# Weights and slots of an expert tile loaded by separate steps, larger middle groups, and a new order of all steps

### What is the reference?

```python
# layer 0: a gated linear recurrence over the tokens, then a mixture of experts
h = rglru(x)                                  # sigmoid gates, cumulative decay and sum
scores = softmax(xt @ Wr); topk_w, topk_idx = top_k(scores, 2)          # 8 experts
out = sum_k topk_w[k] * ((silu(xt @ Wg[e]) * (xt @ Wu[e])) @ Wd[e])     # e = topk_idx[k], 256 hidden
out = out + silu(x @ Sg) * (x @ Su) @ Sd                                # shared expert
# layer 1: causal attention with rotary positions, then a second mixture of experts
Q, K, V = rope(x @ Wq), rope(x @ Wk), x @ Wv
out = softmax(causal(Q K^T / sqrt(C))) V @ Wo
# 8 experts of 176 hidden in bfloat16, top 2 by sigmoid score, relu squared; shared expert in float32
```

### Which lines change?

The groups hold 2, 4, 4, 4 and 2 batches, still 99 tiles. m_load becomes two steps: m_w with the weights, behind the result of tile j - 4, and m_xs with the slots, behind the transposed copy of tile j - 4. The two start-up steps are cut into smaller ones, and the clearing of the slot memories writes pieces of 736 elements where it wrote 128; the second clearing is issued behind the last weight load. The ORDER of every engine is new; in the new list of SyncE up to seven m_xs stand ahead of the m_store of their tile, where four m_load did. Before the first m_xt, TensorE's list had 4 a_xt, 3 s_up0, 4 s_up1 and 2 s_down, and now has 5, 5, 4 and 4.

```diff
-GROUP = (2, 3, 4, 4, 3)
+GROUP = (2, 4, 4, 4, 2)
...
-        clear = sb("clear", [P, P])
+        clear = sb("clear", [P, MAX_TILES * SUB * P // 8])
...
             def w_clear(k):
                 sp.wait_ge(clear_set, 1)
-                n = MAX_TILES * SUB
-                sp.dma_start(xs_dram[k].rearrange("(n p) d -> p n d", p=P), clear[:].unsqueeze(1).to_broadcast([P, n, P])
-                             ).then_inc(xs_cleared[k], 16)
+                n = MAX_TILES * SUB * P
+                sp.dma_start(xs_dram[k].rearrange("(p n) d -> p (n d)", p=P).rearrange("p (k n) -> p k n", k=8),
+                             clear[:].unsqueeze(1).to_broadcast([P, 8, n // 8])).then_inc(xs_cleared[k], 16)
...
-            def m_load(j):
+            def m_w(j):
                 g, r = TILE_GROUP[j], j % W_RING
                 i = j - TILE0[g]
                 sp.wait_ge(y_tile_done, upto(y_tile_done, j - W_RING, 1))
...
                 sp.dma_start(w_tile[:, r], weights[:, bass.ds(W_EXPERT + EXPERT + e * EXPERT, EXPERT)]
                              ).then_inc(w_tile_in[r], 16)
+
+            def m_xs(j):
+                g, r = TILE_GROUP[j], j % W_RING
+                i = j - TILE0[g]
                 sp.wait_ge(xg_done, upto(xg_done, j - W_RING, 1))
                 sp.wait_ge(scattered[g % 2], scattered_by(g))
                 sp.dma_start(xs_tile[:, r], xs_dram[g % 2][i * SLOTS:(i + 1) * SLOTS].rearrange("(n p) d -> p n d", p=P)
```

SyncE's list from its start, before and after:

```diff
-        w_first a_load a_load w_rest w_clear w_clear a_load a_load a_load r_store s_store r_store t_load s_store
-        t_load m_load m_load m_load m_load a_load r_store a_load m_store m_load a_load m_store m_load m_store m_load
+        a_load w_head a_load w_shared w_attn w_clear w_16 w_16 w_16 w_16 w_clear a_load a_load s_store s_store
+        r_store a_load t_load m_w m_w m_w m_w a_load s_store r_store a_load t_load s_store a_load m_xs m_xs m_xs m_xs
+        r_store m_xs m_xs m_xs a_load m_w m_store m_w m_store m_xs m_xs a_load m_w m_store m_xs a_load m_w m_w
```

More of the change, by code:

```diff
@@ L63 @@
[L63 to L72, removed]
@@ new lines @@
+        r_up.34 s_down.2 a_xt.6 a_logits.7 s_up0.15 m_xt.3 m_xt.0 m_xt.4 r_up.26 m_up.71 m_up.30 m_down.4 m_down.5
+        m_up.26 m_xt.7 m_xt.3 m_up.10 m_down.4 m_up.52 m_xt.7 a_xt.3 s_up1.64 m_down.1 m_down.5 m_up.70 m_xt.3
+        a_logits.2 m_up.64 m_down.1 m_down.5 m_xt.7 m_xt.3 m_xt.2 s_down.6 m_up.04 m_up.15 m_up.73 r_up.26 s_up0.01
+        m_down.7 m_down.2 m_down.4 m_xt.6 m_xt.0 m_up.53 m_xt.7 a_xt.2 m_up.46 m_up.01 a_logits.7 m_down.2 m_down.5
+        m_down.4 m_xt.0 m_xt.3 m_up.61 s_up1.27 m_down.5 m_up.40 s_down.3 r_up.62 m_down.1 s_up0.75 s_up1.40
@@ new lines @@
+        g_count.3 a_xt.6 s_down.2 a_logits.1 s_up0.74 s_up1.50 r_up.63 t_st.2 a_xt.1 a_logits.7 s_up1.54 b_xt.6
+        s_down.3 b_v.21 b_q.7 b_qs.0 b_k.6 b_ks.3 b_su0.7 b_gt.2 b_su1.1 t_st.7 r_up.06 b_sd.2 b_s1.3 b_s02.1 b_s3.7
+        s_up0.06 a_xt.0 a_logits.5 b_u0.0 b_u1.3 b_ur0.1 b_u2.7 b_u3.0 b_ur1.3 b_pt0.5 b_pt1.1 b_pt2.5 b_d0 b_pv.7
+        b_d1 c_u4.1 c_u5.5 c_ur2.0 c_u6.3 c_u7.7 c_ur3.1 b_xt.5 c_d2 s_up1.03 c_d3 b_v.71 b_q.5 b_qs.6 b_k.4 b_ks.2
+        c_out.7 b_su0.1 b_su1.1 b_gt.7 m_xt.5 m_xt.1 b_sd.6 m_up.74 b_s1.5 b_s02.1 b_s3.2 m_xt.7 s_down.7 g_count.7
@@ new lines @@
+        b_u0.5 b_u1.1 b_ur0.4 b_u2.2 b_u3.5 b_ur1.1 b_pt0.4 b_pt1.2 b_pt2.5 b_d0 b_d1 b_pv.4 c_u4.1 c_u5.2 c_ur2.5
+        c_u6.4 c_u7.7 c_ur3.1 m_down.2 m_xt.2 m_up.25 c_d2 c_d3 m_up.47 c_out.1 m_down.2 m_down.6 m_up.54 m_xt.7
+        m_xt.1 m_up.26 m_down.5 m_down.7 m_up.41 m_xt.2 m_xt.6 m_up.57 m_down.4 m_down.2 m_up.16 m_xt.5 m_xt.7
+        m_up.42 m_down.1 m_down.5 m_up.67 m_xt.4 m_xt.2 m_up.15 m_down.6 m_down.4 m_up.72 m_xt.1 r_up.56 m_down.4
+        m_up.71 m_xt.2 m_xt.5 m_up.64 a_xt.7 m_down.2 m_down.5 a_logits.6 m_up.14 s_up0.72 m_xt.5 m_xt.6 s_up1.17
@@ new lines @@
+        m_down.0 s_down.5 m_up.64 m_up.23 m_down.0 m_down.5 m_xt.6 m_xt.4 m_up.23 m_up.05 m_down.6 m_down.4 r_up.23
+        m_xt.0 m_xt.5 s_up0.64 m_up.23 m_up.05 a_xt.6 m_down.1 a_logits.2 s_down.3 m_xt.4 m_xt.6 s_up1.17 m_down.2
+        m_up.03 m_up.46 m_down.5 m_down.2 m_xt.0 m_xt.3 m_up.46 m_up.52 m_down.0 m_down.3 r_up.46 m_xt.5 s_up0.20
+        m_up.34 m_xt.6 m_xt.5 m_up.21 a_xt.3 m_down.6 a_logits.5 s_down.4 m_up.03 m_xt.7 r_up.65 m_down.2 t_st.4
+        m_down.0 m_up.17 m_xt.6 m_xt.5 m_up.23 m_down.4 m_down.0 m_up.16 m_xt.5 s_up0.27 b_xt.3 a_xt.4 b_v.01 b_q.5
@@ new lines @@
+        b_qs.6 b_k.3 b_ks.4 b_su0.5 b_su1.6 a_logits.0 b_gt.1 m_down.2 b_sd.5 b_s1.3 b_s02.6 b_s3.4 m_up.10 s_up1.27
+        m_xt.1 m_down.2 s_down.0 b_u0.7 b_u1.3 b_ur0.6 b_u2.4 t_st.7 m_xt.3 m_xt.2 m_up.01 m_up.32 m_up.03 g_count.0
+        b_pt0.6 b_pt1.4 b_pt2.6 b_d0 b_u3.4 b_ur1.6 b_pv.1 c_u4.7 c_u5.4 c_ur2.6 b_d1 c_u6.1 m_down.7 c_u7.4 c_ur3.6
+        c_d2 m_xt.1 r_up.46 c_d3 b_xt.7 m_down.1 b_v.42 b_q.6 b_qs.3 b_k.5 c_out.7 b_ks.1 b_su0.4 b_su1.2 b_gt.4
+        a_xt.7 m_down.6 b_sd.2 a_logits.3 b_s1.4 b_s02.5 b_s3.7 m_up.61 m_xt.3 m_xt.6 m_up.36 b_u0.4 b_u1.5 b_ur0.1
@@ new lines @@
+        b_u2.7 b_u3.4 b_ur1.5 m_down.3 b_pt0.1 b_pt1.7 b_d0 b_pt2.4 m_up.17 b_d1 b_pv.4 c_u4.5 c_u5.3 c_ur2.1 c_u6.6
+        c_u7.7 c_ur3.4 m_down.5 m_down.3 c_d2 s_up0.16 c_d3 s_up1.74 t_st.5 m_xt.3 m_xt.1 m_up.27 c_out.0 m_up.31
+        s_down.2 m_xt.6 r_up.03 m_up.45 m_down.2 m_down.6 m_xt.0 m_xt.7 m_up.31 a_xt.4 b_xt.2 a_logits.6 b_v.07 b_q.5
+        b_qs.4 b_k.2 b_ks.3 b_gt.0 b_su0.7 b_su1.6 m_down.5 m_up.04 b_s1.7 b_s02.2 b_s3.3 b_sd.6 m_down.1 m_xt.5
+        s_up0.01 b_u0.7 b_u1.2 b_ur0.3 b_u2.7 b_u3.2 b_ur1.5 b_pt0.0 b_pt1.4 b_pt2.3 b_d0 m_down.7 b_pv.0 b_d1 c_u4.4
@@ new lines @@
+        c_u5.3 c_ur2.2 c_u6.5 c_u7.7 c_ur3.0 m_up.14 s_up1.31 t_st.3 m_xt.2 c_d2 m_xt.5 r_up.70 c_d3 m_down.2
+        s_down.5 m_up.41 c_out.7 m_up.30 m_xt.6 s_up0.25 m_up.43 b_xt.6 m_down.7 b_v.10 b_q.4 b_qs.6 b_k.7 b_ks.3
+        b_gt.2 b_su0.5 b_su1.1 m_down.0 m_down.4 b_s1.6 b_s02.2 b_s3.7 b_sd.5 m_xt.3 m_xt.1 m_up.04 m_up.31 b_u0.0
+        b_u1.6 b_ur0.4 b_u2.2 b_u3.7 b_ur1.0 m_down.6 b_pt0.3 b_pt1.4 b_pt2.1 b_d0 b_pv.2 b_d1 c_u4.3 c_u5.4 c_ur2.1
+        c_u6.7 c_u7.0 c_ur3.6 m_down.2 s_up1.34 c_d2 m_xt.2 t_st.1 c_d3 s_down.7 m_up.06 m_xt.3 m_xt.2 m_up.45
@@ new lines @@
+        c_out.1 m_down.7 m_up.03 m_xt.2 r_up.64 b_xt.7 m_down.1 m_down.0 b_v.25 b_q.3 b_qs.6 b_k.4 b_ks.7 b_su0.1
+        b_su1.0 b_gt.2 m_up.51 b_sd.3 m_xt.6 m_xt.0 b_s1.4 b_s02.7 b_s3.2 m_down.5 m_up.16 m_up.05 m_xt.1 t_st.0
+        b_u0.4 b_u1.7 b_ur0.6 b_u2.2 b_u3.5 b_ur1.4 b_pt0.7 b_pt1.1 b_pt2.6 b_d0 b_pv.7 b_d1 c_u4.1 c_u5.6 c_ur2.2
+        c_u6.5 c_u7.4 c_ur3.7 m_down.1 m_down.0 m_up.61 m_xt.0 m_xt.6 g_count.2 m_up.50 c_d2 c_d3 m_down.6 b_xt.4
+        c_out.1 b_v.75 b_q.3 b_qs.6 b_k.4 b_ks.0 b_su0.1 b_su1.7 m_down.5 m_up.21 b_gt.7 b_sd.5 m_xt.2 m_xt.3
@@ new lines @@
+        m_down.6 m_up.74 b_s1.0 b_s02.2 b_s3.1 m_down.3 m_up.67 m_xt.4 t_st.3 m_xt.6 b_u0.0 b_u1.2 b_ur0.7 b_u2.1
+        b_u3.3 b_ur1.0 m_down.2 m_up.46 b_pt0.2 b_pt1.4 b_pt2.2 m_down.6 b_d0 b_pv.7 b_d1 c_u4.4 c_u5.2 c_ur2.1
+        c_u6.3 c_u7.0 c_ur3.6 m_up.74 c_d2 c_d3 m_xt.2 b_xt.1 m_up.30 c_out.6 b_v.75 b_q.2 b_qs.1 b_k.4 b_ks.3
+        b_su0.7 b_gt.5 b_su1.6 m_down.2 m_xt.7 m_xt.1 b_sd.4 b_s1.5 b_s02.3 b_s3.6 m_down.0 m_up.27 m_up.10 b_u0.2
+        b_u1.5 b_ur0.3 b_u2.7 b_u3.6 b_ur1.2 m_down.5 b_pt0.1 b_pt1.3 b_pt2.0 b_d0 b_pv.7 b_d1 c_u4.1 c_u5.3 c_ur2.0
@@ new lines @@
+        c_u6.6 c_u7.2 c_ur3.5 m_down.7 c_d2 m_xt.1 m_xt.3 t_st.0 c_d3 m_up.62 m_up.57 m_xt.1 c_out.3 m_down.0 m_up.46
+        b_xt.5 m_down.1 b_v.23 b_q.7 b_qs.0 b_k.4 b_ks.6 b_gt.5 b_su0.1 b_su1.2 m_down.3 m_xt.7 m_xt.0 b_s1.5 b_s02.4
+        b_s3.1 b_sd.6 m_up.23 m_up.70 b_u0.2 b_u1.5 b_ur0.4 b_u2.3 b_u3.1 b_ur1.2 m_down.5 b_pt0.7 b_pt1.4 b_pt2.0
+        b_d0 b_pv.3 b_d1 c_u4.7 c_u5.4 c_ur2.0 c_u6.1 c_u7.2 c_ur3.5 m_down.3 c_d2 m_xt.7 m_xt.4 m_xt.0 c_d3 m_up.12
+        c_out.5 m_up.37 m_down.4 m_down.0 m_up.61 m_xt.2 m_xt.5 m_down.3 m_up.74 m_up.06 t_st.2 m_down.1 m_xt.5
@@ new lines @@
+        m_xt.3 m_up.70 m_up.42 m_down.1 m_down.5 b_xt.3 m_down.7 b_v.64 b_q.0 b_qs.1 b_k.2 b_ks.5 b_gt.3 b_su0.7
+        b_su1.6 m_xt.4 m_xt.0 m_xt.1 t_st.3 b_sd.2 b_s1.7 b_s02.5 b_s3.6 m_up.43 m_up.01 m_up.40 b_u0.7 b_u1.5
+        b_ur0.3 b_u2.6 b_u3.1 b_ur1.7 m_down.5 b_pt0.4 b_pt1.3 b_pt2.0 b_d0 b_pv.6 b_d1 c_u4.4 c_u5.3 c_ur2.0 c_u6.1
+        c_u7.7 c_ur3.5 m_down.6 m_down.4 c_d2 b_xt.3 c_d3 b_v.01 b_q.7 b_qs.5 c_out.6 b_k.4 b_ks.3 b_su0.2 b_gt.0
+        b_su1.1 m_xt.6 m_xt.7 m_xt.2 t_st.5 b_sd.0 b_s1.4 b_s02.1 b_s3.3 m_up.67 m_up.25 m_up.62 b_u0.6 b_u1.4
@@ new lines @@
+        b_ur0.1 b_u2.7 b_u3.5 b_ur1.3 b_pt0.6 b_pt1.4 b_pt2.1 b_d0 b_pv.6 b_d1 m_down.4 m_down.1 c_u4.7 c_u5.5
+        c_ur2.3 c_u6.6 c_u7.2 c_ur3.4 m_down.1 c_d2 m_xt.7 b_xt.5 c_d3 m_up.36 b_v.24 c_out.1 m_down.7 b_q.5 b_qs.0
+        b_k.3 b_gt.2 b_ks.6 b_su0.4 b_su1.1 t_st.7 b_sd.5 b_s1.0 b_s02.2 b_s3.3 b_u0.6 b_u1.4 b_ur0.1 b_u2.7 b_u3.0
```

(100 more changed lines are left out.)

240 lines of the change are left out of this document (49 added, 191 removed).

### What does the profiler show before the change?

How to read it: one execution, slowest core, us unless ns; L and a number is a source line. 1 busy time by engine, 2 the same in 40 slices (tenths; PEclk the granted TensorE clock), 3 DMA queues, 4 the chain that set the end, 5 groups by cost and what they waited for, 6 DMA issues and landing times.

```text
span 1020.2 us, 15328 instructions
## 1 busy us (share of the span) xinstructions
PE 842.1 (83%) x3941; PEld 566.0 (55%) x3941; DVE 675.4 (66%) x1797; ACT 586.9 (58%) x1134; POOL 339.5 (33%) x329
## 2 busy tenths in 40 slices
...
GB/s 298 137 126 193 147 189 163 175 161 148 124 174 115 208 199 59 170 160 109 167 141 147 177 151 184 182 187 116 183 191 179 152 202 176 59 149 94 81 64 54
DMA packets 143317, 155.35 MB, mean 152 GB/s; under 512 B 13568, under 2 KB 100864, under 8 KB 143232
## 3 DMA queue, kind: packets, MB, share of 16 engines
...
## 4 chain that ended last, share of the span: by engine, by line
PE 53%; issue 13%; DMA 11%; ACT 8%; SPq 6%; DVE 4%; POOL 4%; POOLq 0%; DVEq 0%; ACTq 0%
DMA xs_tile<-xs 9%; PE bank L815 7%; PE bank L789 6%; PE bank L772 6%; PE bank L777 5%; PE bank L939 4%; PE bank L905 3%; PE bank L893 2%; POOL yg L1528 2%; DMA gates<-gate_scratch 2%; PE bank L729 2%; PE bank L732 2%; SPq L624 2%; PE bank L743 2%; PE bank L916 2%
## 5 line engine op out<-in xcount | busy, mean ns | idle before, releaser
L1514 POOL DMA_INDIRECT xs<-xn,index x128 | 132.7, 1036 | 150.8 <-DVE expert_of L1310 113.3
L1528 POOL DMA_INDIRECT yg<-ys,index x128 | 127.7, 998 | 101.2 <-DMA ys<-y_tile 61.3
L1122 ACT ACTIVATE relu<-bank 128x512 bf16<-128x512 f32 x192 | 107.4, 604 | 46.9 <-PE bank L916 28.8
L1354 DVE TENSOR_TENSOR hid_m<-hid_m,bank 128x512 f32<-128x512 f32 x99 | 66.9, 684 | 89.8 <-PE bank L777 71.6
L1535 POOL TENSOR_TENSOR rot<-rot 128x512 f32<-128x512 f32 x32 | 40.8, 1277 | 232.3 <-DVE rot L1394 231.8
L772 PE MATMUL bank<-xg,w_tile 128*128 128x256 f32 x396 | 110.4, 404 | 5.0 <-issue 2.7
L789 PEld LDWEIGHTS bank<-w_tile,hid_m 128*128 128x128 f32 x792 | 100.7, 198 | 15.7 <-issue 10.3
L789 PE MATMUL bank<-w_tile,hid_m 128*128 128x128 f32 x792 | 106.3, 284 | 1.4 <-ACT hid_m L1040 0.6
L777 PE MATMUL bank<-xg,w_tile 128*128 128x256 f32 x396 | 106.4, 393 | 0.0
L1466 DVE TENSOR_TENSOR hid<-relu 128x512 bf16<-128x512 bf16 x192 | 77.7, 423 | 40.6 <-ACT relu L1122 38.2
L815 PE MATMUL bank<-x1t,w_attn 128*128 128x512 f32 x192 | 92.0, 605 | 2.8 <-ACT x1t L1057 1.5
(11 more groups left out here) (175 smaller groups left out, 1580.0 us busy)
## 6 DMA issues: line engine op xcount, KB each, us to landing
...
gates<-gate_scratch SPq DMA_DIRECT2D x128, 256.0 KB, 4.4
...
```

The costliest lines, as they stand in the source:

```text
L1122: activation(relu16[:, k % 2], Z.bank(name, b)[:], ACT.Relu).then_inc(relu16_done, 1)
L1354: TT(hid_m[:, j % HID_RING], hid_m[:, j % HID_RING], Z.bank("m_up", j, 1)[:], ALU.mult).then_inc(mul_m_done, 1)
L1514: nc.gpsimd.indirect_dma_start(out=xs_dram[g % 2], out_offset=bass.IndirectOffsetOnAxis(ap=at, axis=0), in_=xn0[:, b % XN, n, :], in_offse ...
L1528: nc.gpsimd.indirect_dma_start(out=yg[:, b % 2, c, n, :], out_offset=None, in_=ys_dram[g % 2][0:rows], in_offset=bass.IndirectOffsetOnAxis ...
```

### What were the times without the change?

| | |
|---|---|
| time, median of 3 runs (lowest to highest) | 1022.92 us (1014.12 to 1026.79) |
| time of the profiled execution | 1021.96 us |
| span of the profiled execution | 1020.2 us |
| TensorE matmul busy | 842.1 us, 83% of the span |
| VectorE, ScalarE, GpSimd busy | 675.4, 586.9, 339.5 us |
| mean granted TensorE clock | 0.924 |
| mean transfer rate | 152 GB/s |
| the chain that ended last | PE 53%, issue 13%, DMA 11% |
| tile loads: weights, slots | 99 of 384 KB, 99 of 128 KB |

### What was predicted before the run?

TensorE was taken to set the end, its matmuls busy 842 of 1020 us, leaving 178 us or the granted clock to gain from. Sum: 1023 - 40 + 5 + 8 - 5 = 991 us, range 962 to 1016 us.

### Faster or slower?

New time over old: 0.9345, so faster.

The changed kernel takes 956.0 us (median, 952.39 to 958.48), against 1024.86 us for the kernel before in the same set of runs: a ratio of 0.9345, 95% interval 0.927 to 0.9419. The profiled execution has a span of 954.8 us, 65.4 us less than before.

A forecast was written before the change was run, and what follows sets the result against it.

The forecast's parts named there:

- The largest wait and its cure: TensorE's slot transposes wait 54.0 us for their tile's slots; giving slot loads their own earlier step takes 40 us away.
- 13 us given back: On TensorE, 5 us of new waits for weights and 8 us of other waits, such as gated inputs, moving up.
- the start: Before the first tile, earlier input loads and more shared-expert work fill part of TensorE's idle time: 5 us gained.
- the granted clock: TensorE's clock, named beside its 178 us not busy as a possible place to gain, with no size given.
- the tail: The last stretches, 49.13 of 60 us busy, still hold about four batches without tiles: no gain expected.
- The way to a slower kernel: New orders and a second four-batch group delay first tiles, opening some 40 us of scatter or bank waits mid-kernel: 1030 us.

### Why was the prediction wrong in size and right in cause?

The measured 956.0 us lies below the predicted range of 962 to 1016 us; the forecast was 991 us.

**Main cause.** The slots of a tile were asked for behind the result of the tile four back, although in TensorE's list their transposes stand up to two tiles ahead of the tile's matmuls. Giving slots their own step, issued earlier, is the largest part of the gain. With the slot loads alone split off and moved two tiles earlier in the old kernel, that kernel took 977.31 us against 1020.79 us, 43.5 us less (waits for slots 54.0 to 12.1 us). With the slot loads alone put back behind the weights in the changed kernel, that kernel took 989.59 us against 956.0 us, 33.6 us more (waits from none to 33.6 us). The slots came late and not slowly: the median slot load landed in 3.6 us both in the changed kernel and with the loads put back. In the profiled executions the stretch from the first tile to the last took 797.0 us before and 749.8 us with the slot lead alone, for the same 3438 weight loads; it took 750.6 us with the whole change and 790.4 us with the whole change less the slot lead, for the same 3408.

**The largest wait and its cure: right.** 40 us of the 54.0 us were to go. The lead alone took 41.9 us away, the whole change all of it. The forecast had the transposes up to three tiles ahead of the matmuls; in both lists it is two at most.

**13 us given back (5 for weights, 8 for other waits): near in sum, wrong in kind.** After these charges 27 us of idle time were to go; in the changed kernel the stretch of the tiles has 31.3 us less. So 22.7 us of the 54.0 us of waits came back there, 12.5 us of it in one gap told below and 1.1 us as a wait for a tile's weights. With the lead alone idle time fell from 96.2 to 68.7 us (797.0 less 700.76, 749.8 less 681.11), so at most 14.4 of 41.9 us came back. That trace lacks some matmul records (3413 against 3440 in this stretch), and all of the missing ones are layer 1's bfloat16 matmuls of 512 columns. Three of these in a row take 0.81 us and one 0.38 us, so about 0.2 us each; the 27 missing ones are an estimated 6 us that only looks idle, and about 9 us came back.

**The steps that failed: the start was put at 5 us, and the granted clock got no term.** The sum took 32 us off: 27 us in the tiles and 5 us at the start. The two spans differ by 65.4 us. The 33 us between come from four places: the start (19.5 us of idle time against 5), matmuls that ran shorter (11.2 us against nothing), the tiles (31.3 us of idle time against 27) and the tail (3.4 us against nothing).

**The clock.** The prediction named it as a place to gain, and then added only waits. The matmuls of the second up-projection of a tile, in three kernels (duration in ns: lowest, median, highest), the kernel before first:

```profile
L777 PE MATMUL bank<-xg,w_tile x396: 379/379/634, 87.0 to 877.3; 128*128 128x256 f32 x198
```

the changed kernel:

```profile
L785 PE MATMUL bank<-xg,w_tile x396: 379/379/379, 78.8 to 820.2; 128*128 128x256 f32 x198
```

the changed kernel with the slot loads put back:

```profile
L784 PE MATMUL bank<-xg,w_tile x396: 379/379/634, 79.6 to 859.4; 128*128 128x256 f32 x198
```

After some gaps matmuls ran at the lower of the clock's two levels (1.2 of 2.4 GHz). The kernel before shows it beside a slot wait: start us, us, what, and the wait in brackets.

```profile
98.58 0.41 PE L762 MATMUL bank<-const,xs_tile 128*128 128x128 f32 x2 [1.47 <-DMA xs_tile<-xs]
98.82 0.96 PE L706 MATMUL bank<-w_head,x0t 128*128 128x8 f32 x8
99.63 1.88 PE L789 MATMUL bank<-w_tile,hid_m 128*128 128x128 f32 x8
101.30 1.91 PE L772 MATMUL bank<-xg,w_tile 128*128 128x256 f32 x4
...
107.10 1.03 PE L772 MATMUL bank<-xg,w_tile 128*128 128x256 f32 x4
```

Four matmuls of one form take 1.91 us there and 1.03 us six microseconds later. The same moments by stretch (us, then busy us and instructions of each engine, TensorE first; the granted clock is the third number from the end):

```profile
96.00:98.60 2.60, 1.13 (x7) 0.68 (x5) 1.39 (x5) 0.60 (x1) 0.20 (x1) 1.00 0.95 296
101.00:103.00 2.00, 2.00 (x7) 1.65 (x7) 0.91 (x7) 1.44 (x2) 0.94 (x1) 0.50 1.00 279
107.00:111.00 4.00, 4.00 (x22) 3.48 (x20) 2.65 (x9) 3.09 (x6) 0.00 (x0) 1.00 0.01 3
```

TensorE was busy for 1.13 of 2.60 us up to the end of the wait; from 101 to 103 us the granted clock was 0.50, and from 107 to 111 us 1.00. The Trainium skill, "TensorE: Matmul & The Clock Gate", Part 1, describes the slow level as the default that activity lifts; the trace agrees, with the granted clock of the stretch of the tiles at 0.95 with the slot waits and 0.96 to 0.97 without.

The experiments put a size on it in the stretch of the tiles. The records of weight loads are complete in all traces: with the lead alone in the old kernel they took 479.05 us where they had taken 489.07 us, and with the slot loads put back in the changed kernel 488.63 us where they had taken 476.15 us, so 10.0 us less and 12.5 us more for the same loads. Matmul busy time, with the estimate for missing records added, moves likewise: 14 us less with the lead alone (700.76 to 681.11 us and some 6), 15 us more with the slot loads put back (685.62 to 695.37 us and some 5 for 24 missing). So the lead alone shortened its stretch by 47.2 us, more than the 41.9 us of waits removed: about 33 us of idle time and about 14 us of matmuls.

**The start: right in kind, too small.** 5 us were forecast from earlier inputs and more shared-expert work. The first tile came 10.4 us earlier, and the shorter stretch also took in 52 matmuls that stood later before (busy time there rose by 9.1 us), so 19.5 us of idle time went. Part of it is one pair of steps: the old kernel's VectorE ran the third batch's statistics, which waited 15.0 us for their input, ahead of the first group's router, though that group holds only two batches. With that pair of steps alone moved in the old kernel, the first tile started 8.5 us earlier and the kernel took 1014.54 us against 1020.79 us. The rest lies in the new lists and was not tried alone.

**The tail: wrong, by little.** Nothing was forecast, as about four batches stand behind the last tile in both lists; the tail became 8.6 us shorter. Its weight loads fell from 375 to 354, as some steps of layer 1 now stand ahead of the last tile, and its matmul time fell by 5.2 us with them; its idle time fell by 3.4 us. The old kernel with the slot lead and the moved pair of steps has a tail of 141.3 us, so its gain belongs to the new lists or groups.

**What stays open.** The old kernel with the slot lead and the moved pair of steps took 973.99 us, a ratio of 0.953, against 0.9345 for the whole change. The rest, about 18 us in the medians and 14.8 us in the spans, comes with the new groups and lists; 4.5 us of it lie at the start (78.9 to 74.4 us) and 11.5 us in the tail (141.3 to 129.8 us), and the start holds 52 more matmuls. Groups and lists were not tried apart, since the lists of all engines are written for their groups, so which of them gives it is not shown.

**The way to a slower kernel: did not happen, though one gap appeared.** A second group of four batches was to delay scatters and cost 40 us in the middle. The changed trace has one gap there, between the tiles of the first group and those of the second:

```profile
157.15 1.14 DVE L1370 SCALAR_TENSOR_TENSOR acc<-yg,gate,shared_again 128x128 f32<-128x128 f32 x4 [5.93 <-DMA yg<-ys,index]
159.37 0.63 ACT L1058 ACTIVATE acc<-acc 128x512 f32<-128x512 f32 x1 [7.18 <-DVE acc L1375]
164.88 1.85 PE L714 MATMUL bank<-w_head,x0t 128*128 128x8 f32 x8 [12.55 <-ACT x0t L991]
```

TensorE waited for ScalarE's copy of x0t, which stood in ScalarE's list behind a step that waited 7.2 us for VectorE, and VectorE had waited 5.9 us for gathered rows. So it is a wait for a gather, passed on by the order of ScalarE's list, and none for a scatter or a bank; the stretch of the tiles is still 46.4 us shorter. The longer pieces of the clearings do nothing that can be measured: with short ones the changed kernel took 958.21 us. The Trainium skill, "DMA: Bandwidth & Descriptors", Specifications, asks for transfers of at least 512 B for full rate; the short pieces of 128 float32 have just that, and the trace agrees, with a median of 14.8 us from issue to landing of a clearing in short pieces at the new places against 17.1 us in long ones.
